# Moving the entry norms of batches 2 and 3 in a row of attention steps

## The edit

The entry norms of batches 0 and 1 stay at steps -22 and -14. The moments of batch 2 move from step -6 to step 0, and those of batch 3 from step 2 to step 8; the applications move with them, from -5 to 1 and from 3 to 9. The same list places the power on GpSimd.

```diff
-    ENTER_AT = [FIRST + START * b + 18 for b in range(B)]
+    ENTER_AT = [FIRST + START * b + 18 for b in range(B // 2)] + [START * b for b in range(B // 2)]
```

## The program it belongs to

```python
h = h + L1_attn(layernorm(h))        # causal attention, 8 heads of 64
h = h + L1_ffn(layernorm(h))         # DEPTH = 2 layers of:
    #   x = x + local_attention(qkv(shift_token(x))) @ wo     window 128
    #   x = x + w2 @ (a * gelu(g)),  a, g = w1 @ layernorm(shift_token(x))
```

## Where the time went without the edit

| | |
|---|---|
| time, median of 3 runs | 1655.83 us (1654.2 to 1658.17) |
| the profiled execution's own time | 1658.19 us |
| its span | 1656.6 us |
| TensorE matmul busy | 1517.1 us (92%) |
| VectorE busy | 945.2 us (57%) |
| ScalarE busy | 842.7 us (51%) |
| GpSimd busy | 444.3 us (27%) |
| granted TensorE clock, 876 to 886 us | 1.00 |
| granted TensorE clock, 886 to 902 us | 0.82 |
| granted TensorE clock, 902 to 933 us | 0.98 |
| granted TensorE clock, 933 to 1000 us | 1.00 |
| granted TensorE clock, 1000 to 1018 us | 0.81 |

### One profiled run, no edit

One profiled execution on the slowest core, in us unless ns is written; L12 is line 12 of the kernel. 1 busy time (PEld: TensorE's weight loads), 2 busy tenths in 40 slices (PEclk: granted clock), 3 DMA queues, 4 the chain that ended last, 5 costly groups with the idle time before them and its releaser, 6 DMA issues.

```text
span 1656.6 us, 27068 instructions
## 1 busy us (share of the span) xinstructions
PE 1517.1 (92%) x9146; PEld 956.9 (58%) x9146; DVE 945.2 (57%) x2599; ACT 842.7 (51%) x2040; POOL 444.3 (27%) x316
## 2 busy tenths in 40 slices
PE   6899999864999992999998988999999999999988
PEld 5566667653666661465665555565656565655654
DVE  5488878962111112556557687575756566667541
ACT  3687877631222221466665655556465646464632
POOL 5203030632000004400001443333424334343200
PEclk9999999986999996999999999999999999999999
DMA  4896000424111121340000100000000000000000
GB/s 105 284 348 227 1 1 14 151 81 187 49 45 47 46 83 59 99 140 14 14 1 14 52 4 4 4 4 4 4 4 9 10 4 17 4 30 4 29 14 19
DMA packets 73593, 92.40 MB, mean 56 GB/s; under 512 B 6350, under 2 KB 64788, under 8 KB 73460
## 3 DMA queue, kind: packets, MB, share of 16 engines
q1 hardware_dynamic: 67748, 75.07, 13.6%
q0 software_dynamic: 5712, 15.61, 3.1%
HBM read 39.68 MB, written 48.89 MB: 53 GB/s over the span
## 4 chain that ended last, share of the span: by engine, by line
PE 43%; DVE 10%; issue 4%; ACT 3%; POOL 1%; DMA 0%; ACTq 0%; DVEq 0%; POOLq 0%
PE pair L2007 9%; PE pair L1975 6%; PE pair L1891 5%; PE pair L1922 5%; PE pair L1902 4%; PE pair L1990 3%; PE pair L1942 3%; PE pair L2015 3%; DVE local_prob L1511 2%; DVE xn L1569 2%; ACT local_prob L1685 2%; PE pair L1984 1%; PE pair L1948 1%; DVE sb_w L1528 1%; DVE local_prob L1490 1%
## 5 line engine op out<-in xcount | busy, mean ns | idle before, releaser
L641 DVE TENSOR_TENSOR_SCAN sb_prod<-big,scan_floor 128x128 f32<-128x128 f32 (+3 forms) x256 | 208.5, 879 | 32.3 <-ACT big L717 16.0
L1694 ACT ACTIVATE local_probT<-pair 128x512 f32<-128x512 f32 x192 | 111.4, 593 | 208.8 <-PE pair L1902 207.8
L1685 ACT ACTIVATE local_prob<-local_prob,local_neg_max 128x256 f32<-128x256 f32 (+3 forms) x384 | 190.3, 500 | 22.5 <-DVE local_neg_max L1490 22.1
L1398 POOL TENSOR_TENSOR local_rnorm<-local_norm_sq,half 128x16 f32<-128x16 f32 x32 | 93.2, 2912 | 382.1 <-DVE local_norm_sq L1542 382.1
L2007 PE MATMUL pair<-local_probT,big 128*128 128x512 f32 (+1 forms) x352 | 159.6, 603 | 3.2 <-ACT local_probT L1772 3.2
L1074 PE MATMUL pair<-big,moe_x_inT 128*128 x312 | 149.2, 602 | 0.6 <-ACT moe_x_inT L1039 0.6
L1902 PEld LDWEIGHTS pair<-ident,local_prob 128*128 128x128 f32 x768 | 86.4, 142 | 70.1 <-issue 54.1
L1902 PE MATMUL pair<-ident,local_prob 128*128 128x128 f32 x768 | 118.5, 281 | 4.4 <-DVE local_prob L1506 2.5
L1511 DVE TENSOR_TENSOR local_prob<-local_prob,local_inv 128x512 f32<-128x512 f32 (+1 forms) x128 | 119.0, 930 | 4.4
L1019 DVE TENSOR_TENSOR moe_hidden<-pair,moe_act_gate 128x512 f32<-128x512 f32 x39 | 27.0, 692 | 162.0 <-PE pair L1074 162.0
L717 ACT ACTIVATE big<-pair 128x128 f32<-128x128 f32 (+3 forms) x256 | 98.4, 446 | 33.0 <-PE pair L801 31.5
(11 more groups left out here) (235 smaller groups left out, 2802.8 us busy)
## 6 DMA issues: line engine op xcount, KB each, us to landing
moe_in<-sb_zero SPq DMA_DIRECT2D x1, 17280.0 KB, 53.0
moe_out<-sb_zero SPq DMA_DIRECT2D x1, 17280.0 KB, 103.3
big<-w SPq DMA_DIRECT2D x8, 1024.0 KB, 12.0
moe_x_in<-moe_in SPq DMA_DIRECT2D x39, 128.0 KB, 2.0
moe_out<-moe_y_out POOLq DMA_DIRECT2D x39, 128.0 KB, 2.0
big<-w SPq DMA_DIRECT2D x8, 512.0 KB, 7.5
big<-wqkv SPq DMA_DIRECT2D x2, 1536.0 KB, 6.8
big<-w SPq DMA_DIRECT2D x4, 640.0 KB
```

The costliest lines, as they stand in the source:

```text
L641: dve.tensor_tensor_scan(prod[s % 2][:, qd, 0:w][:, ::-1], keep[s % 2][:, qd, 0:w][:, ::-1], scan_floor[:, N - w:N][:, ::-1], 0.0, ALU.mul ...
L1685: last = act.activation(own, own, ACT.Exp, bias=neg_max[:, a % 2, hd:hd + 1], scale=-1.0, accum_out=sums[:, a % 2, hd:hd + 1])
L1694: act.activation(probT[:, k, :], RING[SLOT["t", no] % 3], ACT.Copy).then_inc(turned_sb, 1)
```

## On the chip

About level: a run takes 0.27% less time than it did.

Over 20 runs each, the changed kernel took 1652.11 us (1643.97 to 1656.59) and the kernel before 1657.47 us (1649.45 to 1662.53). The ratio is 0.9973, with a 95% interval of 0.9961 to 0.9984, so the change is worth 0.27% or 4.5 us (2.7 to 6.5 us).

The account below looks back on a forecast made before the run. TensorE bounds the stretch, but at the entry norm the path runs through VectorE's maxima, ScalarE and back. Gains of 6.6 us less costs of 3.0 us make 3.6 us: 1655.8 to 1652.2 us, range 1648 to 1657.5 us.

Parts of the forecast that it names:

- The moments at step -6 cost 2.0 us: Batch 2's moments ahead of the next maxima: ScalarE waits 2.20 us, then TensorE 2.03 us; moving them gains 2.0 us.
- The clock behind them gives back 1.0 us: Granted clock falls to 0.82 between 886 and 902 us after idle time; of 2.9 us there, 1.0 counted as gain.
- The application at step -5 costs 0.2 us: Batch 2's application at its old place, nearly hidden; moving it gains 0.2 us.
- Steps 2 and 3 lose 2.0 + 1.4 us to batch 3's norm: Old places: moments precede TensorE's 3.27 us wait, application delays maxima before a 1.50 us wait; gains 2.0 and 1.4 us.
- Batch 2's norm costs 2.0 us at steps 0 and 1: New place pushes step 1's maxima back by 2.0 and 1.4 us; dense TensorE absorbs part, 2.0 us counted lost.
- Batch 3's moments at step 8 are free: New place falls into 2.85 us in which VectorE waits for TensorE; costs nothing.
- Its application at step 9 costs 1.0 us: Batch 3's application at its new place, with no such gap in VectorE's work; 1.0 us counted lost.
- The feared chain: Steps 0 and 1 pass 3.4 us to TensorE, clock falls (3 us); losses 8.5 against gains 5.6, 1658.7 us; slower 0.11.

## Review

### Why the prediction was right, and which of its terms were mis-sized

The main cause: the entry norm's moments of batches 2 and 3 stood on VectorE directly ahead of the row maxima, at steps where TensorE was waiting for what hangs on those maxima. Taking them away shortened TensorE's waits from 2.03 us to nothing at step -5 and from 3.27 to 1.30 us at step 3, and the application's move shortened one at step 4 from 1.50 to 0.21 us. With both late norms left out, steps -7 to 13 were 7.88 us shorter than before; the change keeps 4.22 us of that, because its new places are not free and because the clock fell at other places. The time went from 1657.47 to 1652.11 us (ratio 0.9973, 0.9961 to 0.9984), against a forecast of 1652.2 us. The times below are differences between traces, one of each kernel, read at VectorE's output additions and counted from the one of step -7.

- *The moments at step -6 cost 2.0 us.* Right: 1.78 us by step -5, in the changed kernel and also with batch 2's norm moved alone.
- *The clock behind them gives back 1.0 us.* Right in kind, 1.22 us net in size (at most 0.15 us of it is the application's, below). In a window of 6 us the granted clock rose from 0.72 to 1.00, and the 16 + 8 matmuls there took 2.65 us instead of 4.29 us; 0.6 us of that went into a longer wait at step -4 (2.69 against 2.10 us). In six kernels the 16 matmuls took 1.72 to 1.78 us where the moments stood at step -6 and 1.09 us where they didn't. The Trainium skill (TensorE: Matmul & The Clock Gate, section "What's actually happening") says that the clock's default is the halved one and that activity releases it. The trace agrees in kind: the slow matmuls stand right behind the waits.
- *The application at step -5 costs 0.2 us.* Right: 0.15 us with the applications moved alone.
- *Steps 2 and 3 lose 2.0 + 1.4 us to batch 3's norm.* Right: 1.88 + 1.29 us in the changed kernel, 1.98 + 1.28 us with batch 3's norm moved alone.
- *Batch 2's norm costs 2.0 us at steps 0 and 1.* Mis-sized: it cost 0.80 us. I had seen that the maxima start without waiting, and took over half of their delay of 2.0 + 1.4 us for TensorE's. But VectorE being ready says nothing of who reads the result: ScalarE still had a copy to make, and waited 1.08 and 1.16 us; TensorE had projections and an output product queued, and waited 0.64 us and then 0.71 us for a scaling that had kept it 0.62 us before.
- *Batch 3's moments at step 8 are free.* Right: from step 7 to step 9 the changed kernel took 19.34 us, and so did the kernel with batch 2's norm moved alone.
- *Its application at step 9 costs 1.0 us.* This size was not borne out, and that the total came near (1.22 us lost between steps 7 and 13) is luck. The application pushed the scaling of the probabilities at step 10 to the very start of a product on GpSimd, within 0.01 us. In the changed kernel's trace the scaling took 2.44 us (0.69 us when alone, 1.71 us at this place before), TensorE waited 2.65 us for it (0.62 before), and the clock fell to 0.59 of full speed over 8 us: 2.78 us lost between steps 9 and 11. In the two other kernels with the application at step 9 (batch 3's norm moved alone, and the applications moved alone) the scaling took 0.69 us and GpSimd's product 2.44 to 2.46 us instead of 1.90, and TensorE waited 0.90 us: 0.28 us lost. Part of the difference is gone by step 13, because the clock fell at step 11 in those two kernels and not in the changed one. From step 9 to 13 the changed kernel took 44.25 us and those two 43.44 and 43.13 us, against 41.86 to 43.23 us in three kernels without the application there. So the price was 1.0 to 2.4 us in the one trace and up to 1.6 us in the others, and how often the scaling is the one that is slowed is open. The Trainium skill (SBUF — State Buffer, section "Who interferes with whom") says that a VectorE instruction with two SBUF inputs contends with a GpSimd instruction that reads SBUF. The trace agrees: this scaling has two such inputs, and one of the two instructions was long in each of the three traces.
- *A term that the sum left out.* The clock drop at steps 8 and 9 was milder in the changed kernel (0.86 and 0.89 against 0.69 and 0.80), which gave back 1.17 us. With batch 2's norm moved alone it was the same 1.17 us, with batch 3's moved alone 0.08 us.

In the changed kernel's trace the errors balance: costs of 2.0 us instead of 3.0, gains of 6.2 us instead of 6.6, net 4.2 us where 3.6 was forecast. That the number came so near is partly luck, for 1.8 us of it hang on the clock: the same work took 60.73 to 62.57 us between steps 7 and 13 in three kernels without a norm there. The feared chain, in which the new places lower the clock at step 1, did not come: the clock stayed at 1.00 from 933 to 958 us. (Its 8.5 us of losses hold some 0.7 us for a longer low clock at 1000 us that it does not price by itself.) The low clock came at step 10 instead, in the changed kernel alone, behind the wait of 2.65 us.

### What to carry to other kernels

In a pipelined row of steps, work that nobody needs soon belongs behind the point where the bottleneck engine's next input is made, in a step where that engine has work queued; look for the place by the reader's wait, not by the idle time of the engine that does the work. A wait of the matmul engine can cost more than its length when the clock falls behind it, so price it by the duration of the matmuls that follow, up to the next wait: slow matmuls that only fill the next wait cost nothing (with batch 2's norm moved alone, 16 matmuls took 1.98 instead of 1.09 us behind step 3 and nothing was lost). When moved work shifts a two-input VectorE operation against one of GpSimd, look at where both start. To judge a change of a few tenths of a per cent, compare traces between landmarks on either side of it.

### What the runs showed that I had not expected

- Six executions with the same work up to step -7 reached it between 868.84 and 877.37 us, a spread of 8.5 us, twice the effect. The earliest had a granted clock of 0.91 between 300 and 500 us, the latest 0.86. From there to step 1 the two that share the work (batch 2's norm moved, alone or with batch 3's) agree to 0.02 us.
- In the kernel before, waits of TensorE of 1.23, 1.27 and 2.03 us at steps -7 to -5 were followed by a granted clock of 0.72 over 6 us, and one of 2.10 us at step -4 by 0.72 again. With the one of 2.03 us gone, only the second drop was left, behind a wait of 2.69 us.
- The same wait is not always followed by the same clock: behind the wait of step 8 (3.43 to 3.44 us), the 16 matmuls took 1.98 us in the kernel before, 1.49 us with batch 2's norm moved alone, and 1.09 us without the late norms.
- Two instructions on different engines that start within 0.01 us of each other can change a stretch by 2.5 us: whether the scaling of step 10 or GpSimd's product was the long one decided between a loss of 0.28 and of 2.78 us from step 9 to step 11. By step 13 the difference was 0.8 to 1.1 us (43.44 and 43.13 against 44.25 us).
